# Attention of a two-layer megakernel: scores and value steps taken in turn on TensorE, six places for exponentials

## The chip, the cores and the metric

One Trainium2 chip, all 8 of its NeuronCores. Each core runs the same program on its own batch element of 2048 tokens by 1024 features; the weights are the same for all. The metric is the device time of the slowest core in microseconds (us). In the text PE is TensorE, DVE VectorE, ACT ScalarE, POOL GpSimd, and SP the engine whose queue issues most DMAs.

## The reference, cut to what matters

Four sublayers, each with a layer norm ahead of it and a residual around it: a state-space layer (chunked scan), a mixture of 8 experts with the best 2 of each token, an attention with a distance bias, and a low-rank feed-forward layer. Only the third is touched by the change:

```python
qkv = (x @ Wqkv + bqkv).reshape(B, L, 3, n_heads, head_dim)      # 16 heads of 64
scores = jnp.einsum('bqhd,bkhd->bhqk', q, k) / math.sqrt(head_dim)
bias = -jnp.abs(pos[None, :] - pos[:, None])
scores = scores + slopes[None, :, None, None] * bias[None, None]
probs = jax.nn.softmax(scores, axis=-1)
out = jnp.einsum('bhqk,bkhd->bqhd', probs, v).reshape(B, L, D)
return out @ Wout + bout
```

The kernel works with exp(score) times exp(slope x bias), which is a constant table (`toep`), and divides by the sum at the end.

## The kernel before, in words

The program is written with explicit queues: each engine has its own function for each stage, and semaphores order them. The stages are the state-space layer, the experts, a combining stage that also normalises for the attention and makes the first projections, the attention, the output projection and the feed-forward layer.

**Attention.** 16 heads are taken as 8 pairs. A pair has 4 units (one for each block of 512 queries, so 32 units in all), and a unit has up to 16 steps (one for each tile of 128 keys that the bias leaves above nothing; tiles that it makes vanish are left out, which shortens pairs 0, 1 and 2). `STEPS` lists all 456 steps; pairs 0 to 7 have 34, 44, 58, 64, 64, 64, 64 and 64. Step i passes through the engines like this:

- PE, `pe_score_step(i)` (L1683): two matmuls, one for each head, each of which contracts over 64 rows of the array (K transposed by Q), into a PSUM tile of 1024 columns. There are two such tiles, pR for even and pG for odd steps, so the step waits for the exponential of step i-2 (`sc_ex`).
- ACT, `act_exp_step(i)` (L1729): one exponential over both heads, 128x1024, into place i % 4 of the tile `eS`. It waits for the scores (`sc_mm`) and, since the place is taken again, for the value step i-4 (`pv_mm`).
- DVE (L1746): the product with `toep` in place, 128x1024 bf16.
- PE, `pe_value_step(i)` (L1700 and L1705): two matmuls over all 128 rows that add into the PSUM tile pY over the steps of a unit. The second one carries `pv_mm`.

At a unit's end ACT copies one half of pY to `stA` (L1722) and DVE the other to `stB` (L1765); the first value step of the next unit waits for these copies (`u_ev`, `u_ea`). The sums of exponentials then go through DRAM and come back as inverses (`invb`), and POOL multiplies (L1830, L1832) into `OT`, which the output projection reads. A unit has two buffers of stA and stB.

**The order on PE** is written out in `pe_attention`: for even i, the scores of i and i+1, the value steps of i-3 and i-2, and then the pieces of the table `QKV_FILL`, "fill" in what follows: matmuls in twos (L1577, and transposes L1573) that project Q, K and V of the next pair into pT and pS. One such turn of the loop is called a round. Most rounds of pairs 2 to 6 have two pieces (4 matmuls), some one, some three; pair 7 has none. Where step i-3 is the last of a unit, the fill comes between the two value steps instead of behind them. The order on ACT is exponential after exponential, with the unit's end behind the exponential of the even step; DVE does the products, the evacuations of filled projections and the ends of units.

**Memory.** In the attention the region DY holds OT, qk (32 KB on), vt (48), eS (60, 8 KB), wq (68, the QKV weights of two pairs), wo (68, 16 KB, the output weights, over wq when the last projection is done), and stA (84). wq lies over buffers of the combining stage, so `pool_attention` waits for its 4th tile (`c_res`) before it loads the first two pieces. wo is loaded by POOL at unit 28. The feed-forward weights V1, U2, V2 (32, 48, 64) are loaded when the last unit is normalised.

Of the kernel before, what the change touches and what calls it, by code (L numbers as in the profile page):

```python
# [10 lines left out]
BF16 = mybir.dt.bfloat16  # L11
# [13 lines left out]
KB = 1024  # L25
# [273 lines left out]


FFN_AUX, AUXI = ffn_aux()

R_STEP = {min(U_LAST[u] + 14, U_LAST[u + 1] + 4): u for u in range(31)}
assert len(R_STEP) == 31 and sorted(R_STEP, key=R_STEP.get) == sorted(R_STEP)
# [2 lines left out]
def build_program():  # L307
# [17 lines left out]
    with contextlib.ExitStack() as stack:  # L325
# [1195 lines left out]
        OT = P.sb_at("OT", [128, 8, T], BF16, DY)  # L1521
        qk = P.sb_at("qk", [128, 2, 2, T], BF16, DY + 32 * KB)
        vt = P.sb_at("vt", [128, 2, 16, 192], BF16, DY + 48 * KB)
        eS = P.sb_at("eS", [128, 4, 1024], BF16, DY + 60 * KB)
        wq = P.sb_at("wq", [128, 2, 8, 384], BF16, DY + 68 * KB)
        wo = P.sb_at("wo", [128, 8, 1024], BF16, DY + 68 * KB)
        stA = P.sb_at("stA", [128, 2, 512], F32, DY + 84 * KB)
        stB = P.sb_at("stB", [128, 2, 512], F32, DY + 88 * KB)
        invb = P.sb_at("invb", [128, 2, 512], F32, DY + 92 * KB)
# [121 lines left out]
        def pe_attention(pe):  # L1651
            pe.wait_ge(q0_ev, len(FIRST_ORDER))
            for i in range(0, NSTEP + 3, 2):
                turn = i >= 3 and i - 3 in U_LAST.values()
                for j in range(i, min(i + 2, NSTEP)):
                    pe_score_step(pe, j)
                if i >= 3:
                    pe_value_step(pe, i - 3)
                if turn:
                    pe_fill(pe, i)  # L1660
                if 2 <= i < NSTEP + 2:
                    pe_value_step(pe, i - 2)
                if not turn:
                    pe_fill(pe, i)
# [24 lines left out]
        def pe_value_step(pe, j):  # L1689
            p, qc, kt, lo, hi = STEPS[j]  # L1690
            u = 4 * p + qc
            first, last = j == U_FIRST[u], j == U_LAST[u]
            if j == 0:
                pe.wait_ge(v_set, 1)
            if p == 0 and kt >= 8:
                pe.wait_ge(q_ev, qkv_index(0, "t", 1) + 1)
            pe.wait_ge(sc_al, j + 1)
            if first and u >= 1:
                pe.wait_ge(u_ev, u)
            pe.matmul(pY[:, 512 + lo:512 + hi], vt[:, p % 2, kt, 64:192],  # L1700
                      eS[:, j % 4, 512 + lo:512 + hi], start=first, stop=last,
                      skip_group_check=True)
            if first and u >= 1:
                pe.wait_ge(u_ea, u)
            pe.matmul(pY[0:65, lo:hi], vt[:, p % 2, kt, 0:65], eS[:, j % 4, lo:hi],  # L1705
                      start=first, stop=last, skip_group_check=True).then_inc(pv_mm, 1)

        def act_attention(act):
# [14 lines left out]

        def act_exp_step(act, i):
            act.wait_ge(sc_mm, i + 1)
            if i >= 4:
                act.wait_ge(pv_mm, i - 3)
            p, qc, kt, lo, hi = STEPS[i]
            act.activation(eS[:, i % 4, :].rearrange("p (h c) -> p h c", h=2)[:, :, lo:hi],  # L1729
                           pS2[i % 2][:, :].rearrange("p (h c) -> p h c", h=2)[:, :, lo:hi],  # L1730
                           AF.Exp).then_inc(sc_ex, 1)

# [4 lines left out]
        def dve_attention(dve):  # L1737
            for i in range(NSTEP + 4):
                if i < NSTEP:
                    p, qc, kt, lo, hi = STEPS[i]  # L1740
                    if i == U_FIRST[4 * p]:
                        dve.wait_ge(t_ld[p % 2], 16 * (p // 2 + 1))
                    dve.wait_ge(sc_ex, i + 1)
                    off = qc * 512 - kt * 128 + 1920
                    es = eS[:, i % 4, :].rearrange("p (h c) -> p h c", h=2)[:, :, lo:hi]
                    dve.tensor_tensor(es, es, toep[:, p % 2, :, off + lo:off + hi],  # L1746
                                      ALU.mult).then_inc(sc_al, 1)
                    if i % 2 == 1 or i == NSTEP - 1:
                        for pp, kind, b, k in QKV_FILL[i - 1] * (i % 2) + QKV_FILL[i]:
                            if k == 3:  # L1750
                                dve_qkv_evac(dve, pp, kind, b)
                if i in R_STEP:
                    dve_inverse(dve, R_STEP[i])
                if i % 2 == 1:
                    for j in (i - 2, i - 1):
                        if j in U_LAST.values():
                            dve_unit_end(dve, j)
            dve_inverse(dve, 31)
# [48 lines left out]
            sp.dma_start(out=b2_b[:], in_=W["b2"].broadcast_to([128, 1024])).then_inc(b2_ld, 16)  # L1807

        def pool_attention(pool):
            pool.wait_ge(c_res, 4)  # L1810
            for p in range(2):
                pool.dma_start(out=wq[:, p], in_=W["Wqkv"][p]).then_inc(wq_ld[p], 16)
            pool.wait_ge(l_nm[2], NT)
# [5 lines left out]
            for u in range(32):  # L1819
                p = u // 4  # L1820
                if u % 4 == 0 and p + 2 < NPAIR:
                    pool.wait_ge(q_mm, 4 if p == 0 else qkv_done(p))
                    pool.dma_start(out=wq[:, p % 2], in_=W["Wqkv"][p + 2]
                                   ).then_inc(wq_ld[p % 2], 16)
                if u == 28:
                    pool.wait_ge(q_mm, len(QKV_ORDER))
                    pool.dma_start(out=wo[:], in_=W["Wout"]).then_inc(wo_ld, 16)
                pool.wait_ge(ib_ld[u % 2], 32 * (u // 2 + 1))
                sl = slice((u % 4) * 512, (u % 4 + 1) * 512)
                pool.tensor_tensor(OT[0:64, p, sl], stA[0:64, u % 2, :],  # L1830
                                   invb[0:64, u % 2, :], ALU.mult)
                pool.tensor_tensor(OT[64:128, p, sl], stB[64:128, u % 2, :],  # L1832
                                   invb[64:128, u % 2, :], ALU.mult).then_inc(u_nm, 1)
# [10 lines left out]


        def pe_wo(pe):
            pe.wait_ge(wo_ld, 16)
            pe.wait_ge(u_ea, 32)
            pe.wait_ge(u_ev, 32)
            for tt in range(NT):  # L1850
                if tt % 4 == 0:
                    pe.wait_ge(u_nm, 29 + tt // 4)
                if tt >= 3:
                    pe.wait_ge(w_res, tt - 2)
                for nh in range(2):
                    for a in range(8):
                        ins = pe.matmul(acc[tt % 3][:, nh * 512:(nh + 1) * 512],
                                        OT[:, a, tt * 128:(tt + 1) * 128],
                                        wo[:, a, nh * 512:(nh + 1) * 512],
                                        start=(a == 0), stop=(a == 7))  # L1860
                ins.then_inc(w_mm, 1)
                if tt >= 5:
                    pe_transpose_ln(pe, 3, tt - 5, ln_tm3)
# [14 lines left out]
            act_ln_tiles(act, 3, ln_tm3)  # L1878


        V1 = P.sb_at("V1", [128, 2, 4096], BF16, DY + 32 * KB)
        U2 = P.sb_at("U2", [128, 32, 256], BF16, DY + 48 * KB)
        V2 = P.sb_at("V2", [128, 2, 1024], BF16, DY + 64 * KB)
        U1 = P.sb_at("U1", [128, 8, 256], BF16, DY + 92 * KB)
        b2_b = P.sb_at("b2_b", [128, 1024], F32, DY + 84 * KB)
        PT = P.sb_at("PT", [128, 2, T], BF16, DY)
# [223 lines left out]
```

## Time and profile before

| | us |
|---|---|
| median of 3 runs | 2449.54 |
| lowest and highest | 2447.58, 2449.98 |
| profiled execution, its own time | 2445.54 |
| its span, slowest core (core 0) | 2444.0 |
| spans of the 8 cores | 2432.9 to 2444.0 |
| busy PE, DVE, ACT, POOL on core 0 | 2208.4, 1473.8, 980.9, 336.0 |

The profile is of one execution on core 0. Times are microseconds from the span's start unless marked ns. PE's busy time counts a matmul as long as the trace draws it, and matmuls overlap: in the rows below one of 512 columns is drawn 0.38 to 0.39 us long, and the next starts 0.22 us after it. PEld is the load of weights into the array. In timeline rows the figures are start and length, and the bracket tells how long the engine was idle before and which instruction ended that. In rows of windows come the window and its length, then for PE, PEld, DVE, ACT and POOL the busy time with the count of instructions, then the granted PE clock as a share of full speed, the busy share of the DMA engines and GB/s. The attention takes about 571 us of the span, from the first scores at 1645 to the last value step at 2218.

### The profile page before, as it was taken

How to read it: one execution, taken by the hardware profiler on the slowest of the kernel's cores; microseconds unless marked ns; L12 is line 12 of the kernel's file. 1: busy time of each engine (PE TensorE's matmuls, PEld its weight loads, DVE VectorE, ACT ScalarE, POOL GpSimd, SP SyncE). 2: the span in 40 equal slices, each digit the busy share in tenths (PEclk: the TensorE clock that was granted, in tenths of full speed). 3: DMA queues.
4: the chain of work that ended last, by engine and by line, in shares of the span. 5: the costliest groups of instructions: out<-in, count | busy, mean ns of one | idle time of the engine just before them, and what ended most of it. 6: DMA issues, size and time to landing. Idle time of an engine off the chain costs nothing.

```text
span 2444.0 us, 37081 instructions; the slowest of 8 cores (2432.9 to 2444.0 us)
## 1 busy us (share of the span) xinstructions
PE 2208.4 (90%) x12043; PEld 1019.6 (42%) x12272; DVE 1473.8 (60%) x1981; ACT 980.9 (40%) x1221; POOL 336.0 (14%) x346
## 2 busy tenths in 40 slices
PE   2899997999999999999999999367899999978898
PEld 2455554444444444444444455133333333323443
DVE  5365656758666575757566533577677777777322
ACT  5455553330100101010100022265678888884665
POOL 0000000000000000000000244004211111114600
PEclk9999998999999999999999999698999999999999
DMA  5131120869999998888888565782222211125212
GB/s 160 48 57 19 23 48 1 235 138 173 167 170 172 169 156 149 154 151 153 156 151 153 140 229 204 231 278 73 64 65 64 61 40 35 48 49 135 44 55 84
DMA packets 69877, 287.26 MB, mean 118 GB/s; under 512 B 18352, under 2 KB 18624, under 8 KB 51264
## 3 DMA queue, kind: packets, MB, share of 16 engines
q0 software_dynamic: 32928, 186.97, 41.2%
q1 hardware_dynamic: 36048, 97.81, 11.9%
q8 instruction: 111, 1.82, 0.3%
q14 instruction: 70, 0.57, 0.1%
q10 hardware_dynamic: 720, 0.09, 0.0%
HBM read 395.25 MB, written 45.88 MB: 180 GB/s over the span
## 4 chain that ended last, share of the span: by engine, by line
PE 75%; DVE 7%; ACT 5%; issue 5%; DMA 5%; DVEq 2%; POOL 0%; SPq 0%; ACTq 0%; POOLq 0%
PE pR L1064 12%; PE pY L1064 12%; PE pG L1064 12%; PE pR L603 5%; ACT eS L1729 4%; PE pY L1700 3%; PE pY L1705 3%; PE pR L609 3%; PE pG L1683 2%; PE pY L1948 2%; PE pT L1577 2%; PE pS L1577 2%; PE pG L1310 2%; PE pR L1310 2%; DMA yB<-ys_rows 2%
## 5 line engine op out<-in xcount | busy, mean ns | idle before, releaser
L1746 DVE TENSOR_TENSOR eS<-eS,toep 128x1024 bf16<-128x1024 bf16 (+2 forms) x456 | 348.6, 776 | 125.1 <-ACT eS L1729 110.9
L1064 PE MATMUL pY<-wout,win 128*128 128x512 bf16 x1342 | 321.2, 379 | 2.5 <-DVE x1b L1029 1.1
L1064 PE MATMUL pR<-wout,win 128*128 128x512 bf16 x1340 | 320.5, 379 | 1.8 <-DVE wsel L1284 0.3
L1064 PE MATMUL pG<-wout,win 128*128 128x512 bf16 x1330 | 319.9, 380 | 1.9 <-DVE wsel L1284 0.2
L1729 ACT ACTIVATE eS<-pR 128x1024 bf16<-128x1024 f32 (+2 forms) x228 | 222.2, 975 | 94.4 <-PE pR L1683 79.5
L1729 ACT ACTIVATE eS<-pG 128x1024 bf16<-128x1024 f32 (+3 forms) x228 | 225.6, 989 | 18.3 <-PE pY L1705 14.1
L1284 DVE TENSOR_TENSOR wacc<-pG,wacc 128x1024 f32<-128x1024 f32 x128 | 156.8, 1225 | 108.7 <-PE pG L1064 108.2
L1284 DVE TENSOR_TENSOR wacc<-pY,wacc 128x1024 f32<-128x1024 f32 x128 | 156.8, 1225 | 100.6 <-PE pY L1064 99.7
L1284 DVE TENSOR_TENSOR wacc<-pR,wacc 128x1024 f32<-128x1024 f32 x128 | 156.8, 1225 | 87.6 <-PE pR L1064 86.4
L1064 PEld LDWEIGHTS pY<-wout,win 128*128 128x128 bf16 x1368 | 133.8, 98 | 162.6 <-issue 2.4
L1064 PEld LDWEIGHTS pR<-wout,win 128*128 128x128 bf16 x1368 | 133.6, 98 | 161.8 <-issue 1.3
L1064 PEld LDWEIGHTS pG<-wout,win 128*128 128x128 bf16 x1360 | 133.0, 98 | 161.0 <-issue 2.5
L1700 PE MATMUL pY<-eS,vt 128*128 128x512 bf16 (+3 forms) x424 | 159.2, 377 | 26.4 <-DVE eS L1746 13.3
L603 PE MATMUL pR<-lnT,ipw 128*128 128x512 bf16 x739 | 179.9, 387 | 3.0 <-ACT xcO L644 0.7
L1705 PE MATMUL pY<-eS,vt 128*65 128x512 bf16 (+2 forms) x456 | 169.0, 373 | 5.3 <-issue 3.5
L1506 POOL DMA_DIRECT2D win<-w_in x64 | 33.9, 529 | 932.7 <-PE pR L1064 299.4
L1100 ACT ACTIVATE wacc<-pR 128x1024 f32<-128x1024 f32 x22 | 22.6, 1028 | 269.8 <-PE pR L1064 269.8
L1683 PE MATMUL pG<-qk 64*128 64x512 bf16 (+3 forms) x456 | 88.0, 376 | 34.9 <-ACT eS L1729 34.4
L1830 POOL TENSOR_TENSOR OT<-stA,invb 64x512 bf16<-64x512 f32 x32 | 44.4, 1387 | 453.8 <-DMA invb<-inv 453.8
L603 PEld LDWEIGHTS pR<-lnT,ipw 128*128 128x128 bf16 x768 | 71.4, 99 | 83.2 <-issue 14.5
L1100 ACT ACTIVATE wacc<-pG 128x1024 f32<-128x1024 f32 x21 | 21.5, 1026 | 208.4 <-PE pG L1064 208.4
L1978 ACT ACTIVATE Hs<-pY,b 128x512 bf16<-128x512 f32 x128 | 87.2, 690 | 42.2 <-PE pY L1948 40.8
(307 smaller groups left out, 3096.4 us busy)
## 6 DMA issues: line engine op xcount, KB each, us to landing
win<-w_in POOLq DMA_DIRECT2D x64, 1024.0 KB, 10.7
wout<-w_outT POOLq DMA_DIRECT2D x64, 1024.0 KB, 15.3
toep<-toep SPq DMA_DIRECT2D x8, 1984.0 KB, 10.3
xs<-x SPq DMA_DIRECT2D x16, 512.0 KB, 4.7
yA<-ys_rows SPq DMA_DIRECT2D x16, 512.0 KB, 8.2
yB<-ys_rows SPq DMA_DIRECT2D x16, 512.0 KB, 9.0
invb<-inv SPq DMA_DIRECT2D x64, 128.0 KB, 2.9
out<-xres SPq DMA_DIRECT2D x16, 512.0 KB, 2.6
```

The source lines that it names most:

```text
L603: ins = pe.matmul(ps, ipw[:, m % 4, dt, :], lnT[:, dt, b * 512:(b + 1) * 512], start=(dt == 0), stop=(dt == ND - 1))
L609: ins = pe.matmul(ps, dg[:, m % 2, k, :], xraw[:, m % 2, b * 512 + k:b * 512 + k + 512], start=(k == 0), stop=(k == 3))
L1064: ins = pe.matmul(acc[n % 3][:, nh * 512:(nh + 1) * 512], win[c % 3][:, a, dt * 128:(dt + 1) * 128], wout[c % 3][:, a, nh * 512:(nh + 1) * ...
L1284: dve.tensor_tensor(dst, acc[n % 3][:, :], wacc[:, dt, :], ALU.add).then_inc(p_dve, 1)
L1310: ins = pe.matmul(ps[:, nh * 512:(nh + 1) * 512], xgT[:, b % 3, a, :], wsel[a][:, bass.ds(halves[nh], 512)], start=(a == 0), stop=(a == 7))
L1577: ins = pe.matmul(ps[:, :], wq[:, p % 2, a, w0:w0 + 128], lnT[:, a, b * 512:(b + 1) * 512], start=(a == 0), stop=(a == 7))
L1683: ins = pe.matmul(pS2[i % 2][:, h * 512 + lo:h * 512 + hi], qk[hb:hb + 64, p % 2, 1, kt * 128:(kt + 1) * 128], qk[hb:hb + 64, p % 2, 0, qc ...
L1700: pe.matmul(pY[:, 512 + lo:512 + hi], vt[:, p % 2, kt, 64:192], eS[:, j % 4, 512 + lo:512 + hi], start=first, stop=last, skip_group_check= ...
L1705: pe.matmul(pY[0:65, lo:hi], vt[:, p % 2, kt, 0:65], eS[:, j % 4, lo:hi], start=first, stop=last, skip_group_check=True).then_inc(pv_mm, 1)
L1729: act.activation(eS[:, i % 4, :].rearrange("p (h c) -> p h c", h=2)[:, :, lo:hi], pS2[i % 2][:, :].rearrange("p (h c) -> p h c", h=2)[:, : ...
L1746: dve.tensor_tensor(es, es, toep[:, p % 2, :, off + lo:off + hi], ALU.mult).then_inc(sc_al, 1)
L1978: act.activation(Hs[:, j % 4, :], pY[:, (j % 2) * 512:(j % 2) * 512 + 512], AF.Gelu_apprx_tanh, bias=b1[:, fs:fs + 1]).then_inc(v1_ge, 1)
```

## The change

It does four things. `eS` gets six places (NES) instead of four, so an exponential waits for the value step i-6. `pe_attention` takes score i, value step i-3, score i+1, value step i-2. To make room, wq and the output weights move up by 4 KB, and the output weights are split: `wo6` with six of the eight row blocks at wq's place, `wo2` with the last two over the Q rows of even pairs, loaded when the scores of pair 6 are issued and done (`sc_mm` at `U_FIRST[28]`). Since wq reaches 4 KB further, its first loads wait for the 5th combined tile. The feed-forward weights V1, U2, V2 move up by 4 KB.

```diff
+NES = 6
...
-        eS = P.sb_at("eS", [128, 4, 1024], BF16, DY + 60 * KB)
-        wq = P.sb_at("wq", [128, 2, 8, 384], BF16, DY + 68 * KB)
-        wo = P.sb_at("wo", [128, 8, 1024], BF16, DY + 68 * KB)
+        eS = P.sb_at("eS", [128, NES, 1024], BF16, DY + 60 * KB)
+        wq = P.sb_at("wq", [128, 2, 8, 384], BF16, DY + 72 * KB)
+        wo6 = P.sb_at("wo6", [128, 6, 1024], BF16, DY + 72 * KB)
+        wo2 = P.sb_at("wo2", [128, 2, 1024], BF16, DY + 32 * KB)
...
             for i in range(0, NSTEP + 3, 2):
                 turn = i >= 3 and i - 3 in U_LAST.values()
-                for j in range(i, min(i + 2, NSTEP)):
-                    pe_score_step(pe, j)
+                if i < NSTEP:
+                    pe_score_step(pe, i)
                 if i >= 3:
                     pe_value_step(pe, i - 3)
+                if i + 1 < NSTEP:
+                    pe_score_step(pe, i + 1)
                 if turn:
                     pe_fill(pe, i)
...
-            if i >= 4:
-                act.wait_ge(pv_mm, i - 3)
+            if i >= NES:
+                act.wait_ge(pv_mm, i - NES + 1)
...
-            pool.wait_ge(c_res, 4)
+            pool.wait_ge(c_res, 5)
...
-                    pool.dma_start(out=wo[:], in_=W["Wout"]).then_inc(wo_ld, 16)
+                    pool.dma_start(out=wo6[:], in_=W["Wout"][:, 0:6, :]).then_inc(wo_ld, 16)
+                    pool.wait_ge(sc_mm, U_FIRST[28])
+                    pool.dma_start(out=wo2[:], in_=W["Wout"][:, 6:8, :]).then_inc(wo_ld, 16)
...
-            pe.wait_ge(wo_ld, 16)
+            pe.wait_ge(wo_ld, 32)
...
-                                        wo[:, a, nh * 512:(nh + 1) * 512],
+                                        (wo6[:, a] if a < 6 else wo2[:, a - 6])
+                                        [:, nh * 512:(nh + 1) * 512],
...
-        V1 = P.sb_at("V1", [128, 2, 4096], BF16, DY + 32 * KB)
-        U2 = P.sb_at("U2", [128, 32, 256], BF16, DY + 48 * KB)
-        V2 = P.sb_at("V2", [128, 2, 1024], BF16, DY + 64 * KB)
+        V1 = P.sb_at("V1", [128, 2, 4096], BF16, DY + 36 * KB)
+        U2 = P.sb_at("U2", [128, 32, 256], BF16, DY + 52 * KB)
+        V2 = P.sb_at("V2", [128, 2, 1024], BF16, DY + 68 * KB)
```

**A round with fill, PE.** From the end of pair 6, where projections (L1577, after the change L1580) are still filled in. Two scores are L1683 (L1688) into pR and pG, the value steps L1700 and L1705 (L1705 and L1710), and waits are named by semaphore. Before:

```order
5571 L1683 MATMUL pR<-qk 128x512 [waits sc_ex]
5572 L1683 MATMUL pR<-qk 128x512
5573 L1683 MATMUL pG<-qk 128x512 [waits sc_ex]
5574 L1683 MATMUL pG<-qk 128x512
5575 L1700 MATMUL pY<-eS,vt 128x512 [waits sc_al]
5576 L1705 MATMUL pY<-eS,vt 65x512
5577 L1700 MATMUL pY<-eS,vt 128x512 [waits sc_al]
5578 L1705 MATMUL pY<-eS,vt 65x512
5579 L1577 MATMUL pS<-lnT,wq 128x512 x2
```

After:

```order
5571 L1688 MATMUL pR<-qk 128x512 [waits sc_ex]
5572 L1688 MATMUL pR<-qk 128x512
5573 L1705 MATMUL pY<-eS,vt 128x512 [waits sc_al]
5574 L1710 MATMUL pY<-eS,vt 65x512
5575 L1688 MATMUL pG<-qk 128x512 [waits sc_ex]
5576 L1688 MATMUL pG<-qk 128x512
5577 L1705 MATMUL pY<-eS,vt 128x512 [waits sc_al]
5578 L1710 MATMUL pY<-eS,vt 65x512
5579 L1580 MATMUL pS<-lnT,wq 128x512 x2
```

The score into pG has moved behind the first value step (two matmuls), so that each score stands alone between matmuls over all rows; the fill stays where it was.

**The turn of a unit without fill, PE.** The first turn of pair 7. `u_ev` and `u_ea` are the copies of the old unit to stB and stA. Before:

```order
5596 L1683 MATMUL pR<-qk 128x512 [waits sc_ex]
5597 L1683 MATMUL pR<-qk 128x512
5598 L1683 MATMUL pG<-qk 128x512 [waits sc_ex]
5599 L1683 MATMUL pG<-qk 128x512
5600 L1700 MATMUL pY<-eS,vt 128x512 [waits sc_al]
5601 L1705 MATMUL pY<-eS,vt 65x512
5602 L1700 MATMUL pY<-eS,vt 128x512 [waits sc_al,u_ev]
5603 L1705 MATMUL pY<-eS,vt 65x512 [waits u_ea]
```

After:

```order
5596 L1688 MATMUL pR<-qk 128x512 [waits sc_ex]
5597 L1688 MATMUL pR<-qk 128x512
5598 L1705 MATMUL pY<-eS,vt 128x512 [waits sc_al]
5599 L1710 MATMUL pY<-eS,vt 65x512
5600 L1688 MATMUL pG<-qk 128x512 [waits sc_ex]
5601 L1688 MATMUL pG<-qk 128x512
5602 L1705 MATMUL pY<-eS,vt 128x512 [waits sc_al,u_ev]
5603 L1710 MATMUL pY<-eS,vt 65x512 [waits u_ea]
```

The score into pG now stands between the old unit's last value step and the new unit's first, which waits for both copies.

**POOL at unit 28.** The products into OT around the load of the output weights. Before:

```order
273 L1830 TENSOR_TENSOR OT<-stA,invb 64x512 [waits ib_ld1]
274 L1832 TENSOR_TENSOR OT<-stB,invb 64x512
275 L1827 DMA wo<-Wout 128x8192 [waits q_mm]
276 L1830 TENSOR_TENSOR OT<-stA,invb 64x512 [waits ib_ld0]
277 L1832 TENSOR_TENSOR OT<-stB,invb 64x512
```

After:

```order
273 L1837 TENSOR_TENSOR OT<-stA,invb 64x512 [waits ib_ld1]
274 L1839 TENSOR_TENSOR OT<-stB,invb 64x512
275 L1832 DMA wo_171<-Wout 128x6144 [waits q_mm]
276 L1834 DMA wo_172<-Wout 128x2048 [waits sc_mm]
277 L1837 TENSOR_TENSOR OT<-stA,invb 64x512 [waits ib_ld0]
278 L1839 TENSOR_TENSOR OT<-stB,invb 64x512
```

One load has become two, and the second waits for scores (`sc_mm`).

## Rows read from the trace of the kernel before

**Rows 1.** Windows of pairs 2, 4, 7: length, busy us by engine (count)
```profile
1762.40:1832.80 70.40, 64.77 (x337) 25.85 (x342) 54.70 (x81) 54.91 (x62) 12.17 (x9) 1.00 0.22 57
...
1910.40:1988.10 77.70, 72.36 (x361) 27.75 (x368) 59.74 (x87) 64.96 (x69) 12.04 (x9) 1.00 0.20 52
...
2143.30:2216.50 73.20, 54.23 (x253) 18.00 (x258) 53.31 (x72) 64.18 (x69) 12.20 (x9) 1.00 0.21 44
```

**Rows 2.** Timeline, PE and ACT, round with fill: start, us, engine, operation [idle before]
```profile
1935.27 0.39 PE L1683 MATMUL pR<-qk 64*128 64x512 bf16 x2
1935.53 0.39 PE L1683 MATMUL pG<-qk 64*128 64x512 bf16 x2
1935.86 0.39 PE L1700 MATMUL pY<-eS,vt 128*128 128x512 bf16 x1
1936.08 0.38 PE L1705 MATMUL pY<-eS,vt 128*65 128x512 bf16 x1
...
1937.69 0.39 PE L1683 MATMUL pR<-qk 64*128 64x512 bf16 x2
...
1935.82 1.02 ACT L1729 ACTIVATE eS<-pR 128x1024 bf16<-128x1024 f32 x1 [0.43 <-PE pR L1683]
```

**Rows 3.** Timeline of PE, a round without fill (last pair)
```profile
2158.32 0.38 PE L1705 MATMUL pY<-eS,vt 128*65 128x512 bf16 x1
2158.63 0.39 PE L1683 MATMUL pR<-qk 64*128 64x512 bf16 x2
2159.53 0.39 PE L1683 MATMUL pG<-qk 64*128 64x512 bf16 x2 [0.51 <-ACT eS L1729]
2159.86 0.39 PE L1700 MATMUL pY<-eS,vt 128*128 128x512 bf16 x1
```

**Rows 4.** Timeline of ACT in the same round
```profile
2158.36 1.02 ACT L1729 ACTIVATE eS<-pG 128x1024 bf16<-128x1024 f32 x1 [0.26 <-PE pY L1705]
2159.28 1.02 ACT L1729 ACTIVATE eS<-pR 128x1024 bf16<-128x1024 f32 x1
2160.56 1.02 ACT L1729 ACTIVATE eS<-pG 128x1024 bf16<-128x1024 f32 x1 [0.26 <-PE pY L1705]
```

**Rows 5.** Waits, pair 4 (two rows), then pair 7: us, times, longest
```profile
PE pG L1683 <- ACT eS L1729: 3.1, 11, 0.5
...
PE pY L1700 <- DVE stB L1765: 0.9, 2, 0.7
...
PE pG L1683 <- ACT eS L1729: 13.5, 27, 0.5
```

**Rows 6.** Timeline of PE, pair 3, second score behind a round with less fill
```profile
1908.42 0.39 PE L1683 MATMUL pG<-qk 64*128 64x512 bf16 x2 [0.25 <-ACT eS L1729]
```

**Rows 7.** Timeline of ACT at the end of a unit
```profile
2183.28 0.59 ACT L1722 ACTIVATE stA<-pY 65x512 f32<-65x512 f32 x1 [0.31 <-PE pY L1705]
...
2183.77 1.01 ACT L1729 ACTIVATE eS<-pG 128x1024 bf16<-128x1024 f32 x1
```

**Rows 8.** Timeline of GpSimd and DVE, pair 7: products beside GpSimd's, then one alone
```profile
2187.10 1.26 POOL L1830 TENSOR_TENSOR OT<-stA,invb 64x512 bf16<-64x512 f32 x1 [17.45 <-DMA invb<-inv]
2187.25 3.94 DVE L1746 TENSOR_TENSOR eS<-eS,toep 128x1024 bf16<-128x1024 bf16 x3 [0.22 <-ACT eS L1729]
...
2188.42 1.62 POOL L1832 TENSOR_TENSOR OT<-stB,invb 64x512 bf16<-64x512 f32 x1
...
2159.49 0.69 DVE L1746 TENSOR_TENSOR eS<-eS,toep 128x1024 bf16<-128x1024 bf16 x1 [0.59 <-ACT eS L1729]
```

**Rows 9.** Timeline of the combining stage: loads of wq, fifth tile, first reader
```profile
1572.04 1.16 POOL L1812 DMA_DIRECT2D wq<-Wqkv  x2 [27.94 <-DVE xres L1421]
...
1575.08 1.28 DVE L1421 SCALAR_TENSOR_TENSOR xres<-yB,gate,xres 128x1024 f32<-128x1024 f32 x1
...
1585.29 4.68 PE L1621 MATMUL pR<-lnT,wq 128*128 128x512 bf16 x15 [0.45 <-issue]
```

**Rows 10.** Operations on the tile wo: the load of the output weights
```profile
L1827 POOL DMA_DIRECT2D wo<-Wout x1: 591/591/591, 2169.1 to 2169.1; - x1
```

More of the change, by code:

```diff
@@ L1700, in pe_value_step @@
             pe.matmul(pY[:, 512 + lo:512 + hi], vt[:, p % 2, kt, 64:192],
-                      eS[:, j % 4, 512 + lo:512 + hi], start=first, stop=last,
+                      eS[:, j % NES, 512 + lo:512 + hi], start=first, stop=last,
                       skip_group_check=True)
@@ L1704, in pe_value_step @@
                 pe.wait_ge(u_ea, u)
-            pe.matmul(pY[0:65, lo:hi], vt[:, p % 2, kt, 0:65], eS[:, j % 4, lo:hi],
+            pe.matmul(pY[0:65, lo:hi], vt[:, p % 2, kt, 0:65], eS[:, j % NES, lo:hi],
                       start=first, stop=last, skip_group_check=True).then_inc(pv_mm, 1)
@@ L1725, in act_exp_step @@
             act.wait_ge(sc_mm, i + 1)
-            if i >= 4:
-                act.wait_ge(pv_mm, i - 3)
+            if i >= NES:
+                act.wait_ge(pv_mm, i - NES + 1)
             p, qc, kt, lo, hi = STEPS[i]
-            act.activation(eS[:, i % 4, :].rearrange("p (h c) -> p h c", h=2)[:, :, lo:hi],
+            act.activation(eS[:, i % NES, :].rearrange("p (h c) -> p h c", h=2)[:, :, lo:hi],
                            pS2[i % 2][:, :].rearrange("p (h c) -> p h c", h=2)[:, :, lo:hi],
@@ L1744, in dve_attention @@
                     off = qc * 512 - kt * 128 + 1920
-                    es = eS[:, i % 4, :].rearrange("p (h c) -> p h c", h=2)[:, :, lo:hi]
+                    es = eS[:, i % NES, :].rearrange("p (h c) -> p h c", h=2)[:, :, lo:hi]
                     dve.tensor_tensor(es, es, toep[:, p % 2, :, off + lo:off + hi],
```

## The prediction

> **What bounds the kernel now.** I read the times first: the profiled execution took 2445.54 us against a median of 2449.54, so every sum below is made against 2445.5 and 4.0 us are added at the end. Then a table of busy time by head pair [rows 1]. The attention is the only place where PE's order changes. The window of pair 4, which stands for pairs 3 to 6, lasts 77.7 us while projections of the next pair are filled in, and PE is busy 72 of them; the last pair has no fill, lasts 73.2 us, and PE is busy only 54. ACT is busy 65 and 64 us. So PE paces pairs 2 to 6, and something that is not work paces the last one.
>
> The timelines of PE and ACT show what. With fill [rows 2], one round (two steps and four filled matmuls) runs from score to score in 2.42 us without a wait: score to score 0.26 us, score to value 0.33, value to value 0.22. Without fill [rows 3] the order is value, score at 2158.63 (0.31 after it), then an idle PE until the second score at 2159.53, which waits for an exponential. On ACT [rows 4] two exponentials start 0.92 us apart and the next after 1.27: a round takes 2.19 us where ACT alone needs 2 x 0.92 = 1.84. The ring is: an exponential starts at 2158.36, the second score that reuses its PSUM tile starts 1.17 later, the older value step's second matmul starts 0.55 after that (0.33 + 0.22) and takes 0.38, and 0.10 later the exponential that waits for this value step starts: 1.17 + 0.55 + 0.38 + 0.10 = 2.20. The view of waits [rows 5] counts it: the second score waits 27 times in the last pair, and 11 times in pair 4, where a round with less fill comes too early for it [rows 6].
>
> **The change, part by part.**
>
> Order of PE, rounds without fill (last pair, 32 rounds). The second score now stands behind the older value step. It may start 1.17 after the exponential two back; its own exponential can start 0.55 after it (1935.27 to 1935.82 in [rows 2]). The ring is then 1.72 us, below ACT's 1.84. PE's round is two times (score to value 0.33, value to value 0.22, value to score 0.31) = 1.72, also below. So ACT sets the round: 0.92 a step. A unit of 16 steps is 14.7 us, plus its end on ACT, where the copy to stA pushes the next exponential by 0.49 [rows 7], plus 0.15, my estimate for the value step that has to wait for both copies: 15.4 us. Now it is 73.2 / 4 = 18.3. Against that stands DVE. While GpSimd multiplies into OT (1.26 + 1.62 us a unit) three products take 3.94 us instead of 3 x 0.69 = 2.07 [rows 8]: 1.9 us late. Ahead of a value step the new ring has 0.6 us of slack: its start is 3 x 0.92 - 0.23 = 2.53 us behind its exponential's, and the product is done 1.13 + 0.69 + 0.1 behind it ([rows 4, 8]). DVE then gains 0.92 - 0.69 = 0.23 a step. I take 0.9 us of stall a unit: 16.3 us, a saving of 2.0 a unit, 8 in the pair, of which I leave 0.5 to its first round, whose start pair 6 sets: **-7.5 us**. Bounds: no stall (-11), the whole 1.9 and a turn as dear as now (-4).
>
> Order of PE, rounds with fill (pairs 2 to 6). Scores use half of the array's rows each, the others all of them, and the rows show a price at each change: 0.31 and 0.33 instead of 0.22. The new order changes twice more a round. It adds 0.31 + 0.33 - 0.22 = 0.42 and saves a score behind a score, 0.22 to 0.26: +0.18 us, times 32 rounds +5.8 us a pair. What goes is the wait of the second score: 3.1 us in 11 waits as listed, and since a matmul is drawn 0.39 long but lets the next one start after 0.22, each is 0.17 longer in starts: 3.1 + 1.9 = 5.0 us. At the turns of units the last value step now comes 0.2 us earlier and the copies with it, against waits of 0.9 + 2 x 0.17 us [rows 5]; I take -0.8 with what the later exponentials no longer wait for. Sum 5.8 - 5.0 - 0.8 = 0 a pair; I take -0.3 for five pairs together **-1.5 us**, bounds +1 and -1.2 a pair (+5 and -6). Is the cover there? DVE and ACT have it: 59.7 and 65 of 77.7 us [rows 1].
>
> One rule speaks against the change. The rows give 0.09 to 0.11 us a switch. The Trainium skill, TensorEngine Tiling (Array Packing), Tiling Modes, Key Properties, says that "Mode switching requires drain". If a switch cost the part of a matmul that others overlap, 0.38 - 0.22 = 0.16, two more a round would be +0.12 beyond the above; that is a rival below. The isolated score of [rows 3] is switched to and from at 0.31 and 0.33, so the trace bears out a cost but only two thirds of that.
>
> Pairs 0 and 1: many narrow steps, waits for loads and copies; the same added 0.42 and removed gaps, in 39 rounds. **0**, bounds -3 and +3.
>
> Six places. An exponential waited for the value step four back, now for six back. But in the new order PE issues exactly that value step ahead of the score (i-3 before i+1), so four places would not wait either. **0**. What GpSimd delays on DVE is cured by no number of places, since PE takes the value steps in turn.
>
> Weights for QKV one tile later. wq needs 4 KB more of wacc's place, so POOL's two loads wait for the fifth combined tile: from 1572.04 to about 1576.4, when the row at 1575.08 ends [rows 9]. The first reader runs at 1585.29, 13.2 us after the issue. The load moves behind the next yA, yB and xres loads, so these wait less and it waits more; the stage then goes on at DVE's pace. **0**, bounds -2 and +4.9 (the whole delay shows).
>
> Output weights in two pieces. One more issue on POOL, 0.6 us, between two products that are 15 us apart; its added wait, all scores of pair 6, is over 20 us before it is reached (pair 6 ends at 2143.3, the issue is at 2169.1 [rows 1, 10]); PE reads them after 2216.5, where the last pair's window ends. **0**. The cover is 47 us; if the last pair were shorter by 11 there would be 36, so nothing is late next. The FFN weights only move by 4 KB; they start after the last unit, as now: 0.
>
> Sum: -7.5 - 1.5 = -9, so 2445.5 - 9 = 2436.5 for such an execution, and 2440.5 in medians. About 0.2% (4.9 us) is what a measurement of this kernel can tell from no change.
>
> **The rivals.**
> 1. *Switches at a full drain* (slower). Place: pairs 2 to 6, 157 rounds. At 0.16 a switch the two new ones add 0.12 x 157 = 19 us, and the last pair's round is 1.84, where ACT and PE collide and only -5 is left. 2449.5 - 1.5 + 19 - 5 = 2462. It decides once a new switch costs more than 0.13 us. Against it: [rows 2, 3]. Chance 0.06. The page TensorEngine Tiling (Array Packing) of the Trainium skill, cited above, speaks for it.
> 2. *The second score finds a new wait* (slower). It is now queued behind the older value step, which waits for DVE. If in pairs 2 to 6 the old 5 us a pair come back as waits for late products, 4 x 5.8 + 29 x 0.18 = 28 us are added and 7.5 saved: 2470; half of it gives 2456. It decides when products come over 2 us late; [rows 8] shows 1.9, once a unit. Chance 0.08.
> 3. *Small gain.* Stalls behind GpSimd eat more of the last pair (-4) and the pairs with fill stand at 0 or +1: 2445 to 2450. Chance 0.18.
> 4. *More than forecast*: the last pair at 15.4 a unit and pairs 2 to 6 by -1.2 each: -17, 2432.5. Inside my own case.
> 5. *The six places are idle*: this changes the reason, not the time; I hold it true at 0.8.
>
> **How the numbers follow.** My case, 2431 to 2444: chance 0.68. Same by rival 3: 0.18. Slower by rivals 1 and 2: 0.14, of which half lies above 2454. The range 2431 to 2454 keeps all but a tenth on either side; the likeliest case alone is 2431 to 2444. Chances: faster 0.68, same 0.18, slower 0.14.
>
> **What would show it.** In the profile after: units of the last pair 16 to 16.5 us apart, exponentials there mostly 0.92 apart in runs; the wait of scores for exponentials near nothing in all pairs; PE starts of value to score 0.31 and score to value 0.33 twice a round; rounds with four filled matmuls at 2.58 instead of 2.42, those with two at 2.15; pairs 3 to 6 within 1 us of 77.7; no exponential that waits for a value step. I am wrong if a switch shows over 0.36, if pairs 3 to 6 move by over 2 us, or if the attention starts over 3 us later.

## The result, and the profile after

The changed kernel takes 2443.2 us in the median of 9 runs, the kernel before 2449.98 in 9 runs beside them. Three of the nine runs of each kernel took 3 to 16% longer (2522 to 2831 us), in those of the changed kernel with one die at a lower granted clock (0.81 to 0.90), and the ratios leave such runs out. The ratio is 0.9973, 95% interval 0.9962 to 0.9984: 6.6 us faster (0.0027 x 2450), with 4 to 9 inside the interval. The profiled execution took 2440.82 us.

Where the time went is best seen stage by stage. The table below is worked out from the traces of the two profiled executions: the first exponential of steps 0, 136 and 392 on ACT is the border of pairs 0 to 2, 3 to 6 and 7; the start of the last one ends pair 7. Means over the eight cores, us:

```
                        combining   pairs 0-2   pairs 3-6   pair 7   to first GELU   rest    span
before                       93.8       184.8       310.4     72.0            76.4   150.2   2438.2
after                        93.9       184.6       311.3     64.2            76.4   150.5   2433.0
```

The last pair gives 7.8 us, pairs 3 to 6 cost 0.9, all other stages are level to 0.3 us. Within pairs 0 to 2 pair 0 takes 50.9 us against 52.4, pair 1 63.4 against 63.3 and pair 2 70.3 against 69.1; these three scatter from core to core. The start of the combining stage, 1550.7 and 1552.0 us into the span, lies ahead of everything that the change touches.

The windows of pairs 2, 4 and 7 after, on core 5 (columns as in [rows 1]):

```profile
1765.20:1836.40 71.20, 69.02 (x345) 23.70 (x346) 55.42 (x81) 54.42 (x62) 12.44 (x9) 1.00 0.21 56
1914.20:1992.20 78.00, 77.20 (x370) 25.00 (x369) 60.38 (x87) 63.94 (x69) 12.05 (x9) 1.00 0.18 51
2147.60:2212.80 65.20, 57.63 (x256) 15.67 (x256) 52.33 (x73) 61.51 (x69) 13.76 (x10) 1.00 0.24 50
```

Against [rows 1] the last pair's window is 8 us shorter. In pair 4 PE is busy 77.2 of 78.0 us instead of 72.4 of 77.7: its waits are nearly gone, and its time is not shorter. PE's timeline of a round with four filled matmuls tells why:

```profile
1934.00 0.39 PE L1688 MATMUL pR<-qk 64*128 64x512 bf16 x2
1934.32 0.39 PE L1705 MATMUL pY<-eS,vt 128*128 128x512 bf16 x1
1934.55 0.38 PE L1710 MATMUL pY<-eS,vt 128*65 128x512 bf16 x1
1934.86 0.39 PE L1688 MATMUL pG<-qk 64*128 64x512 bf16 x2
1935.18 0.39 PE L1705 MATMUL pY<-eS,vt 128*128 128x512 bf16 x1
1935.41 0.38 PE L1710 MATMUL pY<-eS,vt 128*65 128x512 bf16 x1
1935.63 0.59 PE L1580 MATMUL pS<-lnT,wq 128*128 128x512 bf16 x2
1936.06 0.59 PE L1580 MATMUL pT<-lnT,wq 128*128 128x512 bf16 x2
1936.59 0.39 PE L1688 MATMUL pR<-qk 64*128 64x512 bf16 x2
```

From score to score 2.59 us (mostly 2.58) where [rows 2] had 2.42. Each score has 0.32 behind it and 0.31 ahead of it, where two value matmuls stand 0.22 apart. The 2.42 of [rows 2] is not the least that the old order takes: in pair 4, six of the 17 rounds with the same matmuls take 2.37, and in those the second score stands 0.22 to 0.23 behind the first and not 0.26. One of them before the change:

```profile
1920.49 0.39 PE L1683 MATMUL pR<-qk 64*128 64x512 bf16 x2
1920.71 0.38 PE L1683 MATMUL pG<-qk 64*128 64x512 bf16 x2
...
1922.86 0.39 PE L1683 MATMUL pR<-qk 64*128 64x512 bf16 x2
```

So two more switches of the array cost 0.16 us against the one kind of round and 0.21 against the other, 0.08 to 0.10 each. The loads of weights (PEld) in the trace after go with this: those of the score at 1934.86 start at 1934.86, with its own matmuls, while those of the filled matmul at 1935.63 start at 1935.41, 0.22 ahead of it. A load is drawn 0.10 us long, about as long as the price; that the price is this load is not shown, as no run separates the two.

The waits of the second scores for exponentials, 34.4 us over the whole trace before, are these in the view of groups after, the last column being idle time and what ended it:

```profile
L1688 PE MATMUL pG<-qk 64*128 64x512 bf16 (+3 forms) x456 | 87.8, 380 | 0.7 <-ACT eS L1734 0.5
```

In the last pair ACT now runs back to back:

```profile
2158.25 1.02 ACT L1734 ACTIVATE eS<-pR 128x1024 bf16<-128x1024 f32 x1
2159.16 1.03 ACT L1734 ACTIVATE eS<-pG 128x1024 bf16<-128x1024 f32 x1
2160.06 1.04 ACT L1734 ACTIVATE eS<-pR 128x1024 bf16<-128x1024 f32 x1
```

0.90 to 0.91 us a step; [rows 4] had 0.92 and 1.27 in turn. What is left of waiting in this pair, from the view of waits:

```profile
PE pY L1705 <- DVE stB L1770: 4.0, 4, 1.0
PE pY L1705 <- DVE eS L1751: 3.4, 6, 0.8
```

Four turns of units at 1.0 us each. One of them:

```profile
2165.49 1.12 ACT L1734 ACTIVATE eS<-pR 128x1024 bf16<-128x1024 f32 x1
...
2166.87 1.08 ACT L1734 ACTIVATE eS<-pG 128x1024 bf16<-128x1024 f32 x1
...
2167.23 0.38 PE L1705 MATMUL pY<-eS,vt 128*128 128x512 bf16 x1 [1.01 <-DVE stB L1770]
...
2168.30 1.02 ACT L1734 ACTIVATE eS<-pR 128x1024 bf16<-128x1024 f32 x1 [0.35 <-PE pR L1688]
```

ACT takes 2.81 us for the two steps instead of 1.81: about 0.5 for the copy to stA ahead of the exponential at 2166.87, and about 0.5 because the next score is queued on PE behind the new unit's first value step, which waits for DVE's copy to stB.

The other 3.4 us are waits for DVE's products, in the rows around GpSimd's work:

```profile
2152.11 1.78 POOL L1837 TENSOR_TENSOR OT<-stA,invb 64x512 bf16<-64x512 f32 x1 [17.30 <-DMA invb<-inv]
...
2153.41 3.90 DVE L1751 TENSOR_TENSOR eS<-eS,toep 128x1024 bf16<-128x1024 bf16 x4 [0.65 <-ACT eS L1734]
...
2153.95 1.62 POOL L1839 TENSOR_TENSOR OT<-stB,invb 64x512 bf16<-64x512 f32 x1
...
2156.26 0.38 PE L1705 MATMUL pY<-eS,vt 128*128 128x512 bf16 x1 [0.58 <-DVE eS L1751]
```

Four products start in the 3.90 us from 2153.41 (four alone take 4 x 0.69 = 2.76), and the value step at 2156.26 waits for one of them.

### The profile page after: what moved, and what is told of

Read it like the earlier page. It is cut to its first block, busy times and chain, and to the rows that moved or that the text cites. A ratio compares the mean times of both kernels' runs of the same rounds, so it can differ in the third digit from the quotient of the medians.

```text
span 2439.3 us, 37310 instructions; the slowest of 8 cores (2423.0 to 2439.3 us)
## 1 busy us (share of the span) xinstructions
PE 2250.3 (92%) x12272; PEld 1002.3 (41%) x12272; DVE 1470.6 (60%) x1981; ACT 974.3 (40%) x1221; POOL 336.1 (14%) x347
## 4 chain that ended last, share of the span: by engine, by line
PE 77%; DVE 7%; DMA 5%; issue 4%; ACT 4%; DVEq 2%; SPq 1%; POOL 0%; ACTq 0%; POOLq 0%
PE pR L1066 12%; PE pG L1066 12%; PE pY L1066 12%; PE pR L605 4%; PE pY L1705 4%; PE pR L611 3%; PE pY L1710 3%; PE pY L1956 2%; ACT eS L1734 2%; PE pT L1580 2%; PE pS L1580 2%; PE pR L1688 2%; PE pG L1688 2%; PE pG L1312 2%; PE pR L1312 2%
## 5 line engine op out<-in xcount | busy, mean ns | idle before, releaser
L1705 PE MATMUL pY<-eS,vt 128*128 128x512 bf16 (+2 forms) x456 | 173.5, 380 | 28.2 <-DVE eS L1751 15.5
L605 PE MATMUL pR<-lnT,ipw 128*128 128x512 bf16 x768 | 184.8, 386 | 0.4 <-ACT xraw L642 0.2
L1710 PE MATMUL pY<-eS,vt 128*65 128x512 bf16 (+2 forms) x456 | 169.5, 372 | 0.0
L1102 ACT ACTIVATE wacc<-pY 128x1024 f32<-128x1024 f32 x21 | 21.6, 1027 | 205.8 <-PE pY L1066 205.8
## 6 DMA issues: line engine op xcount, KB each, us to landing
wout<-w_outT POOLq DMA_DIRECT2D x64, 1024.0 KB, 16.3
```

The costliest lines, as they stand in the source:

```text
L605: ins = pe.matmul(ps, ipw[:, m % 4, dt, :], lnT[:, dt, b * 512:(b + 1) * 512], start=(dt == 0), stop=(dt == ND - 1))
```

## The experiments

All are built on the kernel before or on the changed one, and each is compared with the kernel before on the same chip. First the same table for those whose stages matter, means over the eight cores of each profiled execution:

```
                                pairs 0-2   pairs 3-6   pair 7    ratio to before
before                              184.8       310.4     72.0
the change                          184.6       311.3     64.2    0.9973 (0.9962 to 0.9984)
new order alone                     185.0       311.1     64.3    0.9968 (0.9946 to 0.9989)
six places alone                    186.3       308.0     66.9    0.9962 (0.9938 to 0.9986)
six places, order in pair 7         186.2       308.2     64.3    0.9970 (0.9928 to 1.0011)
fill between the scores             192.1       327.7     72.0
order by round, six places          183.2       304.9     64.2    0.9944 (0.9930 to 0.9959)
order by round, four places         183.3       304.7     64.5
the change, small products          179.5       311.1     61.2
```

Pairs 0 to 2 scatter by some us from core to core (180.6 to 186.6 within the trace before). In the kernel before and the change pairs 3 to 6 and pair 7 repeat within 0.8 us; where both scores come first with six places, the cores lie up to 2.1 us apart in pairs 3 to 6 (307.7 to 309.8 with the new order in pair 7). The rows without a ratio are of one profiled execution each.

### The new order alone

The kernel before with only this; four places, the old layout, one load of wo, and wq behind the 4th tile stay.

```diff
-                for j in range(i, min(i + 2, NSTEP)):
-                    pe_score_step(pe, j)
+                if i < NSTEP:
+                    pe_score_step(pe, i)
                 if i >= 3:
                     pe_value_step(pe, i - 3)
+                if i + 1 < NSTEP:
+                    pe_score_step(pe, i + 1)
```

> The kernel before with the new order on TensorE alone: four places, old layout, one load of the output weights, wq behind the 4th tile. My theory (the order carries the whole gain; places, layout and split loads are worth nothing): the same as the change, 0.997 of before (about 2443 us), last pair 64 us, its rounds 1.81 to 1.84 us, rounds with four filled matmuls 2.58 us, and no exponential that waits for a value step. Rival (the six places are needed for it): exponentials wait for value steps four back, last pair over 68 us and a ratio of 0.999 or more.

Measured: 2441.59 us in the median of 12 runs, ratio 0.9968 (0.9946 to 0.9989), pairs 3 to 6 at 311.1 and pair 7 at 64.3 us, which is the change. In the waits of the attention ACT's exponentials have these and no other releasers but 0.2 us of issue, so none waits for a value step (before it was 14.1 us in 40 waits):

```profile
ACT eS L1731 <- PE pR L1685: 107.5, 166, 8.9
...
ACT eS L1731 <- PE pG L1685: 6.9, 14, 1.5
```

So the six places, the new layout, the second load of output weights and the later load of wq are worth nothing measurable in the new order, and cost nothing measurable. My theory held.

### Six places alone

The changed kernel with the old order, the diff above taken backwards.

> The changed kernel with the old order on TensorE (both scores first), so six places, new layout and split loads alone. Theory (in the old order the exponential of the odd step waits for the value step four back, and six places take that wait away without adding a switch of the array): last pair's round from 2.20 to about 1.97 us (the odd exponential starts 0.92 behind the even one; from it 1.17 to the second score, then 1.29 for it and two value steps, 0.55 to the next even exponential: 3.01 = one round and a half of a pair), pair 7 at 66 to 68 us against 72; in pairs 3 to 6 rounds of four filled matmuls stay at 2.42 us, the wait of the second score behind a round with less fill stays (0.4 us), its echoes go: 74 to 76 us a pair against 77.6. Together 0.993 to 0.996 of before, so faster than the change. Rival (the places are idle in any order, since the ring over the two PSUM tiles binds): 0.9995 to 1.0005, pair 7 at 72, pairs 3 to 6 at 77.6.

Measured: 2441.22 us, ratio 0.9962 (0.9938 to 0.9986); pair 7 at 66.9 us as expected, pairs 3 to 6 at 308.0, so 77.0 each instead of 74 to 76. I expected it to be faster than the change; the intervals of the two ratios overlap, and the time does not tell them apart. The places are not idle in the old order. The exponentials of the last pair show it:

```profile
2157.27 1.02 ACT L1732 ACTIVATE eS<-pR 128x1024 bf16<-128x1024 f32 x1 [0.17 <-PE pR L1686]
2158.19 1.02 ACT L1732 ACTIVATE eS<-pG 128x1024 bf16<-128x1024 f32 x1
2159.09 1.03 ACT L1732 ACTIVATE eS<-pR 128x1024 bf16<-128x1024 f32 x1
2160.00 1.04 ACT L1732 ACTIVATE eS<-pG 128x1024 bf16<-128x1024 f32 x1
2161.19 1.02 ACT L1732 ACTIVATE eS<-pR 128x1024 bf16<-128x1024 f32 x1 [0.15 <-PE pR L1686]
```

Two rounds take 3.92 us, 1.96 each, against 4.40 before; no exponential waits for a value, only every fourth for its scores. In the waits of pair 4 and of the last pair, the second score still waits for the exponential, less than in [rows 5] (3.1 us in 11, and 13.5 in 27):

```profile
PE pG L1686 <- ACT eS L1732: 2.6, 9, 0.5
...
PE pG L1686 <- ACT eS L1732: 7.2, 16, 0.5
```

The echoes that six places remove were smaller than I took them for: 0.6 us a pair (77.6 to 77.0), where I expected 1.6 to 3.6. The wait that stays comes from the two PSUM tiles, and no place for exponentials takes it away. The change and the six places alone are two ways to nearly the same time: one cures the ring and pays for switches, the other pays nothing and cures part of it.

### The new order in the last pair only

Six places, both scores first in pairs 0 to 6.

```diff
+                apart = i >= U_FIRST[28]
                 if i < NSTEP:
                     pe_score_step(pe, i)
+                if not apart and i + 1 < NSTEP:
+                    pe_score_step(pe, i + 1)
                 if i >= 3:
                     pe_value_step(pe, i - 3)
-                if i + 1 < NSTEP:
+                if apart and i + 1 < NSTEP:
                     pe_score_step(pe, i + 1)
```

> The changed kernel with the new order in the last pair only (rounds from step 392 on) and the old order in pairs 0 to 6, six places throughout. Theory (the switches of the array cost what the waits gave back in pairs 2 to 6, and only the last pair profits): last pair 64 us as in the change, pairs 3 to 6 as in the run with six places alone (74 to 76 us): 0.991 to 0.994 of before. Rival (switches cost nothing and pairs 2 to 6 are bound elsewhere): same time as the change, 0.997, pairs 3 to 6 at 77.8.

The time did not decide: 0.9970 with an interval of 0.9928 to 1.0011. The stages do: 308.2 and 64.3 us, that is, each part has what its own order gives (308.0 and 64.3), and the two are independent. In pairs 3 to 7 that is 3 us better than the change, less than the 7 to 15 that I expected, for the same reason as in the run before.

### The fill between the two scores

The kernel before, in which nothing moves between the second score and the value steps, but the fill goes between the two scores, so that the array is switched twice more in each round that has fill.

```diff
-                for j in range(i, min(i + 2, NSTEP)):
-                    pe_score_step(pe, j)
+                if i < NSTEP:
+                    pe_score_step(pe, i)
+                if not turn:
+                    pe_fill(pe, i)
+                if i + 1 < NSTEP:
+                    pe_score_step(pe, i + 1)
...
-                if not turn:
-                    pe_fill(pe, i)
```

> The kernel before (four places, old layout) with the fill moved between the two scores of a round instead of behind the value steps: score, fill, score, value, value. Nothing moves between scores and value steps, but the array is switched two times more in each round with fill. Theory (a switch costs 0.09 to 0.11 us, whatever stands behind it): in pairs 3 to 6 rounds with four filled matmuls at 2.58 us or a little above, never 2.42, score to fill 0.32 and fill to score 0.31; the last pair stays at 72 us with rounds of 2.20. Rival (the 0.18 us a round of the change comes from the value steps' own waits and not from switching): rounds stay at 2.42.

Measured: 2472.36 us in the one profiled execution; rounds with four filled matmuls at 2.58 us, the last pair at 72.0. PE's timeline of one, on the slowest core:

```profile
1952.67 0.39 PE L1685 MATMUL pR<-qk 64*128 64x512 bf16 x2
1952.99 0.61 PE L1577 MATMUL pT<-lnT,wq 128*128 128x512 bf16 x2
1953.44 0.59 PE L1577 MATMUL pS<-lnT,wq 128*128 128x512 bf16 x2
1953.96 0.39 PE L1685 MATMUL pG<-qk 64*128 64x512 bf16 x2
1954.29 0.39 PE L1702 MATMUL pY<-eS,vt 128*128 128x512 bf16 x1
...
1954.94 0.38 PE L1707 MATMUL pY<-eS,vt 128*65 128x512 bf16 x1
1955.26 0.39 PE L1685 MATMUL pR<-qk 64*128 64x512 bf16 x2
```

Score to fill 0.32, fill to score 0.31: the price is that of the switch, whatever stands behind it, 0.09 to 0.10 us above the 0.22 of two matmuls of one kind. In the rounds with a turn of a unit, where both scores still stand first, something came on top. A turn of pair 4 on the same core:

```profile
1949.19 0.39 PE L1685 MATMUL pR<-qk 64*128 64x512 bf16 x2
1950.09 0.39 PE L1685 MATMUL pG<-qk 64*128 64x512 bf16 x2 [0.51 <-ACT eS L1731]
...
1950.86 1.03 PE L1577 MATMUL pT<-lnT,wq 128*128 128x512 bf16 x4
1952.15 0.38 PE L1702 MATMUL pY<-eS,vt 128*128 128x512 bf16 x1 [0.26 <-DVE stB L1767]
...
1952.67 0.39 PE L1685 MATMUL pR<-qk 64*128 64x512 bf16 x2
```

The score ahead of it came 1.29 us behind its first, so its exponential is late too, and the second score of the turn waits 0.51 us for it; another 0.26 goes into the wait for the copy to stB. The turn is 3.48 us, where three of the four turns of pair 4 take 2.80 to 2.84 in the kernel before. That I had not expected: the edit is a clean measure of switches, and not of whole pairs.

### The order chosen by round

If a pair of switches costs about 0.17 us (an estimate from the rounds above) and a wait of the second score 0.4, the order should follow the fill. The changed kernel with both scores first where this round and the one before have at least two pieces:

```diff
+        def pe_apart(i, turn):
+            if i >= NSTEP:
+                return True
+            now, last = [sum(kind != "t" for j in range(max(k, 0), min(k + 2, NSTEP))
+                             for _, kind, _, _ in QKV_FILL[j]) for k in (i, i - 2)]
+            return not (now >= (3 if turn else 2) and last >= 2)
...
+                apart = pe_apart(i, turn)
```

`apart` is then used as in the diff of the run with the new order in the last pair only.

> The changed kernel with the order chosen for each round: both scores first where this round and the one before it have two or more filled pieces of projections (transposes not counted; three at a unit's turn), score by score elsewhere, so everywhere in the last pair. Theory (a pair of switches costs 0.17 us and is worth it only where the second score would have waited): 10 rounds of each pair 3 to 6 and 18 of pair 2 go from 2.58 to 2.41 us and no wait comes back: pairs 3 to 6 at 76.1 us each (304 to 305 together, against 311 in the change and 308 with six places alone), last pair 64 us, in all 0.993 to 0.995 of before. Rival (the waits come back behind mixed rounds, or pairs 2 to 6 have another floor near 77): pairs 3 to 6 at 308 or more, the same as the run with the new order in the last pair.

Measured: 2435.29 us in the median of 7 runs, ratio 0.9944 (0.9930 to 0.9959), faster than both kernels; pairs 3 to 6 at 304.9 us together, 76.2 each, pair 7 at 64.2. The windows of pair 4 and of the last pair on the slowest core, and then PE's longest waits in pair 4, of which none is that of a second score:

```profile
1912.60:1989.30 76.70, 75.37 (x370) 25.49 (x368) 60.80 (x87) 63.82 (x68) 12.05 (x9) 1.00 0.18 52
...
2141.90:2207.20 65.30, 57.61 (x256) 15.66 (x255) 51.88 (x72) 61.64 (x69) 13.53 (x10) 1.00 0.24 50
```

```profile
PE pY L1715 <- DVE stB L1780: 0.5, 1, 0.5
PE pY L1715 <- DVE eS L1761: 0.4, 1, 0.4
PE pR L1698 <- DVE qk L1592: 0.3, 1, 0.3
```

So 1.6 us a pair came (311.3 to 304.9 in four), close to what was expected, and the rival with a floor near 77 fell.

### The same with four places

The same table of rounds on the kernel before.

> The same choice of order by round on the kernel before, with four places and the old layout. Theory (in a round of both scores first the second exponential cannot start before 0.92 behind the first, 1.47 us into the round, and the value step four back is done at 1.29, so four places do): pairs 3 to 6 at 304 to 305 us, last pair 64, as with six. Rival (places matter where both scores come first): pairs 3 to 6 over 306 us, with waits of exponentials for value steps.

Measured in one execution (2446.57 us), in which cores 2 and 3 had a granted clock of 0.89 and 0.90 in the feed-forward stage, so that only its attention is read: pairs 3 to 6 at 304.7, pair 7 at 64.5 us, as with six. No exponential waits for a value step from pair 4 to 6 in it. The places are idle here too: where both scores come first only behind a full round, the value step four back is done in time.

### GpSimd's products cut short

The changed kernel with the two products of each unit over 16 of 512 columns; the rest of the normalised output is not computed.

```diff
-                sl = slice((u % 4) * 512, (u % 4 + 1) * 512)
-                pool.tensor_tensor(OT[0:64, p, sl], stA[0:64, u % 2, :],
-                                   invb[0:64, u % 2, :], ALU.mult)
+                sl = slice((u % 4) * 512, (u % 4) * 512 + 16)
+                pool.tensor_tensor(OT[0:64, p, sl], stA[0:64, u % 2, 0:16],
+                                   invb[0:64, u % 2, 0:16], ALU.mult)
...
```

> The changed kernel with GpSimd's two products of each unit cut from 512 to 16 columns; the other columns of the normalised attention output are left undone. Theory (the last pair's rounds of 2.3 to 2.8 us that are no turns of units are DVE's products held up beside GpSimd's): these rounds vanish, every round that is no turn at 1.81 to 1.84 us, products at 0.69 us, the last pair from 64.2 to 61 us; pairs 3 to 6 stay at 311, since they have slack for it. Rival (they come from elsewhere, the loads of toep or weights or the inverses on DVE): the long rounds stay and the last pair stays over 63 us.

Measured in one execution (2432.95 us): the last pair at 61.2 us instead of 64.2, pairs 3 to 6 at 311.1 as before. No round of the last pair that is not a turn is over 1.83 us on the slowest core (22 at 1.83, five at 1.72). DVE's busy time in the last pair falls from 52.3 to 46.7 us, POOL's from 13.8 to 4.6:

```profile
2144.00:2206.40 62.40, 57.31 (x251) 16.01 (x255) 46.70 (x72) 60.79 (x69) 4.63 (x10) 1.00 0.24 52
```

PE's waits for products in it:

```profile
PE pY L1705 <- DVE stB L1770: 4.0, 4, 1.0
...
PE pY L1705 <- DVE eS L1751: 0.6, 2, 0.3
```

The wait for DVE's products falls from 3.4 to 0.6 us and the four turns stay. So the stalls of the last pair are DVE's products beside GpSimd's, 3.0 us in four units.

Pairs 0 to 2 came out 5 us shorter too (179.5 against 184.6), of which pair 1 has 4.1 (59.3 against 63.4). There the trace of the change has waits of another kind, gone with the products cut short: the copies to stB and stA wait for GpSimd to be done with their buffers, 4.4 and 4.0 us in three waits each in pair 1. How much of the 4.1 us these waits are was not measured by itself.

## Why the prediction was right, and where it was not

It gave 2440.5 us and faster at 0.68; the measured median is 2443.2, 0.8 us inside the upper end of its likeliest case, and the change of -6.6 us stands against -9.

**The last pair, -7.5: held, measured -7.8.** ACT sets its pace, the ring and PE are below it, and the unit came to 65.2 / 4 = 16.3 us by its window, as forecast. That the sum fits so well is in part luck, as three of its terms were off and cancel: steps stand 0.905 us apart instead of 0.92 (0.24 a unit), and a turn costs ACT two steps in 2.81 us instead of 1.81, 1.0 us where I had 0.49 + 0.15: the copy to stA was sized right, and the wait for the copy to stB is about 0.5 and not 0.15. The stall behind GpSimd was taken at 0.9 us a unit; with its products cut it is 3.0 / 4 = 0.75.

**Pairs 2 to 6, -1.5: mis-sized, measured +0.9 in pairs 3 to 6.** (Pair 2 is 1.2 longer, but it is as long, 70.3, with six places in the old order, so this is not put down to the order.) The terms +5.8 - 5.0 - 0.8 made 0 a pair, and measured is +0.2 (0.9 / 4). I took -0.3 instead, which no row stood for: that step failed, in size and in sign. The terms themselves were off as well. Counted from start to start in pair 4 of the kernel before, the second scores stand 5.8 us in sum beyond 0.22 behind the first (32 of them), and with 0.22 as what a score behind a score takes, the switches add 0.42 - 0.22 = 0.20 a round, 6.4 a pair. That leaves +0.6, against 0.4 measured in pair 4 (77.7 to 78.1, means of the cores), so that little is left of the -0.8 at the turns. The rounds came out as written, 2.58 and 2.15, the second scores' waits fell to 0.7 us in the whole trace, the switches to and from a lone score stand at 0.31 and 0.32: both halves of the balance are seen, and they nearly cancel. For pairs 3 to 6 the forecast was -1.2, so this is 2.1 us off, nearly the whole excess of the forecast (9 against 6.6); by the time alone that excess is not resolved, since the interval is 4 to 9.

**Six places: 0, held** for the new order, and shown by the run with the new order alone, which has four. That they would do something in the old order I had not weighed in the prediction; they are worth 7.5 us there (5.1 in the last pair, 2.4 before it).

**wq one tile later, output weights in two, pairs 0 and 1: 0, held.** The combining stage is 93.9 us against 93.8, and 94.4 in the run with the new order alone, which has the old wait for wq. The bound of +4.9 was mis-added: from 1572.04 to 1576.4 is 4.4. Pairs 0 and 1 together are 1.4 us shorter, inside their scatter and the bounds.

**The rivals.** A switch at a full drain, 0.16 us, did not come: the lone score has 0.10 and 0.09. Its sum for the last pair was wrong: a round there has four switches, and with 0.38 at each it is 2 x (0.38 + 0.22 + 0.38) = 1.96 us, not 1.84, so that PE and not ACT would have set the pace. The Trainium skill's rule that mode switching requires a drain (TensorEngine Tiling (Array Packing), Tiling Modes, Key Properties) is borne out in kind by the run with the fill between the scores, where two more switches brought rounds of 2.37 and 2.42 to 2.58 with the same matmuls in them. Its price here is 0.08 to 0.10 us a switch. The new wait of the second score behind late products shows clearly in the last pair alone, 3.4 us of it, as in my own case; in pair 4 no wait of a value step for a product is listed. The small gain was right in pairs 3 to 6 (0 or +1 a pair) and wrong in the last pair.

**GpSimd beside DVE.** The prediction had a product slowed by its neighbour on GpSimd only as a duration. The Trainium skill, SBUF — State Buffer, Who interferes with whom, says that a DVE instruction with two SBUF inputs contends with a GpSimd instruction that reads SBUF. The trace agrees: with GpSimd's products short, DVE was busy 5.6 us less in the last pair for the same 64 products.

## What to carry to other kernels

When an engine is full but also waits, price both sides before moving its work: here taking the waits out (5 to 6 us a pair) cost as many us in switches of the array, and only the stage with slack on PE gained. Choose such an order where its gain is larger than its price, round by round, rather than once for the whole loop; that was worth another 7 us. And before buffers are added, ask whether the new order leaves anything that waits for them.

## What the runs showed that I had not expected

- Six places with the old order and four with the new one reach the same time by different ways: 308.0 + 66.9 = 374.9 us for pairs 3 to 7, against 311.1 + 64.3 = 375.4.
- Back-to-back exponentials of 128x1024 start 0.90 to 0.92 us apart in long runs, mostly 0.90, and the drawn length of one grows from 1.02 us to 1.12 (1.14 with GpSimd's products cut short) meanwhile; in pairs of two they mostly stood 0.92 apart.
- A score that comes later in its own round is paid for in the next: with the fill between the scores the turn of a unit took 3.48 us instead of 2.80 to 2.84, with nothing changed in the turn itself. The pairs grew by 4.3 us (81.9 against 77.6), and how these divide between switches, turns and waits that went was not measured by itself.
